# Four max products moved into the pass over the experts' hidden layers of each batch

### What does this kernel compute?

```python
attn = jnp.einsum('bhnd,bhmd->bhnm', q, k) * scale   # + bias in the first attention
attn = jax.nn.softmax(attn, axis=-1)                 # the row maximum is taken off first
out = jnp.einsum('bhnm,bhmd->bhnd', attn, v)
...
h = jax.nn.gelu(jnp.einsum('td,edh->teh', xf, W1) + b1[None], approximate=False)   # 8 experts
y = jnp.einsum('teh,ehd->ted', h, W2) + b2[None]
out = jnp.einsum('ted,te->td', y, mf)                # mf: the best two experts of each token
```

### Which lines change?

In slot 48, behind the products of the second expert (`e == 1`), TensorE now issues four max products, those of the next slots, and the slot's own place takes the fifth. The slots 51, 54, 57 and 60, which hold FY0 to FY3, issue none, so that the lead of the max products goes from 46 to 50 slots in slot 48 and steps back to 46 by slot 60. VectorE's reductions, GpSimd's split of the maxima, the `turn` and the DMA of the maxima follow the new places: in these pairs the `turn` goes from slot 55 to slot 52, and the split from slot 49 to slot 48. No arithmetic changes.

```diff
@@ -53,6 +53,7 @@
 N_ACC = SUPERS // 2
 LEAD = 14
 TURN = 5
+AHEAD = 4
 RING_USES = SUPER + 1
 TILES = 8
 ATTN = SUPERS * SUPER
@@ -297,6 +298,18 @@
     return a, b, q % 2, q % SUPERS // 2
 
 
+def max_tiles(side, n):
+
+
+    def extra(m):
+        for slot in range(m, max(m - 3 * AHEAD, -1), -1):
+            if any(x[0] == "FW" for x in side.get(slot, ())):
+                return AHEAD - (m - slot) // 3
+        return 0
+
+    return range(n + SUPER + LEAD + (extra(n - 1) if n else 0), n + SUPER + LEAD + extra(n) + 1)
+
+
 def before_phase(kind, it):
 
     if kind == "first":
@@ -629,10 +642,9 @@
                 if kind == "first":
                     max_dma(kind, it, n0, 0)
                 for n in range(n_tiles(kind)):
-                    ahead = n + SUPER + LEAD
-                    if ahead % SUPER == TURN:
+                    for ahead in max_tiles(side, n):
                         q = ahead // SUPER - 1
-                        if kind != "last" or q < SUPERS:
+                        if ahead % SUPER == TURN and (kind != "last" or q < SUPERS):
                             max_dma(kind, it, n0, q, last=(kind == "last" and q == SUPERS - 1))
                     for k, stage in enumerate(side[n]):
                         side_stage(stage, found[n, k], n0 + n if kind == "first" or kind == "pair" and 0 < it < B - 2 else 0)
@@ -684,7 +696,7 @@
                                     start=(j == 0), stop=(j == 3))
                 return mm
 
-            def side_stage(stage, n, tile, slot):
+            def side_stage(stage, n, tile, slot, between=()):
                 name, b, k, is_last, *more = stage
                 if name in ("TOKA", "TOKB"):
                     half = name == "TOKB"
@@ -789,6 +801,8 @@
                         for par, half in enumerate(HALVES):
                             eng.matmul(both[par][:, :], MS[half, e, :], MTb[half, :], start=False, stop=True)\
                                 .then_inc(fw_ready, 1)
+                        for where in between if e == 1 else ():
+                            nat(*where)
                     eng.wait_ge(he_ready, at(2 * E * b + 2 * (E - 1)))
                 elif name.startswith("FY"):
                     e = int(name[2:]) - 1
@@ -889,17 +903,19 @@
                 for n in range(n_tiles(kind)):
                     if kind == "first" and n == LATE:
                         eng.wait_ge(s_rest, N_SET[s_rest])
+                    tiles = max_tiles(side, n)
+                    between = [(kind, it, n0, m) for m in tiles[:-1]]
                     for k, stage in enumerate(side[n]):
-                        side_stage(stage, found[n, k], n0 + n, n)
-                    ahead = n + SUPER + LEAD
-                    q = ahead // SUPER
-                    if ahead % SUPER == TURN and (kind != "last" or q <= SUPERS):
-                        turn(n0, q, last=(kind == "last" and q == SUPERS))
+                        side_stage(stage, found[n, k], n0 + n, n, between)
+                    for m in tiles:
+                        if m % SUPER == TURN and (kind != "last" or m // SUPER <= SUPERS):
+                            turn(n0, m // SUPER, last=(kind == "last" and m // SUPER == SUPERS))
                     scores_first = n % HEADS >= 2
                     if scores_first:
                         scores(kind, it, n0, n, side, found)
-                    if kind != "last" or q < SUPERS:
-                        nat(kind, it, n0, ahead)
+                    for m in tiles[len(between):]:
+                        if kind != "last" or m < ATTN:
+                            nat(kind, it, n0, m)
                     if not scores_first:
                         scores(kind, it, n0, n, side, found)
                     if n % HEADS == 1 and n > 1:
@@ -1282,14 +1298,14 @@
                         for ll in range(2):
                             ins = eng.tensor_tensor(WS[:, ll, 0:HID], WS[:, ll, 0:HID], ident, ALU.add)
                         ins.then_inc(s_late, 1)
-                    ahead = n + SUPER + LEAD
-                    q = ahead // SUPER
-                    if ahead % SUPER == TURN and (kind != "last" or q <= SUPERS):
-                        rows_out(n0, q, last=(kind == "last" and q == SUPERS))
-                    if kind != "last" or q < SUPERS:
-                        reduce_tile(n0, ahead)
-                        if ahead % SUPER == SUPER - 1:
-                            super_max(n0, q)
+                    for m in max_tiles(side, n):
+                        q = m // SUPER
+                        if m % SUPER == TURN and (kind != "last" or q <= SUPERS):
+                            rows_out(n0, q, last=(kind == "last" and q == SUPERS))
+                        if kind != "last" or q < SUPERS:
+                            reduce_tile(n0, m)
+                            if m % SUPER == SUPER - 1:
+                                super_max(n0, q)
                     for k, stage in enumerate(side[n]):
                         side_stage(stage, found[n, k])
 
@@ -1432,10 +1448,9 @@
                 for n in range(n_tiles(kind)):
                     if kind == "first" and n == LATE:
                         eng.wait_ge(s_rest, N_SET[s_rest])
-                    ahead = n + SUPER + LEAD
-                    q = ahead // SUPER
-                    if ahead % SUPER == SUPER - 1 and (kind != "last" or q < SUPERS):
-                        split_max(n0, q)
+                    for m in max_tiles(side, n):
+                        if m % SUPER == SUPER - 1 and (kind != "last" or m < ATTN):
+                            split_max(n0, m // SUPER)
                     for k, stage in enumerate(side[n]):
                         side_stage(stage, found[n, k])
 
```

### What does the profiler show before the change?

How to read it: one execution, slowest core, us unless ns; L and a number is a source line. 1 busy time by engine, 2 the same in 40 slices (tenths; PEclk the granted TensorE clock), 3 DMA queues, 4 the chain that set the end, 5 groups by cost and what they waited for, 6 DMA issues and landing times.

```text
span 4206.8 us, 62368 instructions
## 1 busy us (share of the span) xinstructions
PE 3919.8 (93%) x21509; PEld 1301.6 (31%) x21509; DVE 2902.9 (69%) x4956; ACT 2727.7 (65%) x4896; POOL 859.5 (20%) x1263
## 2 busy tenths in 40 slices
PE   6988999999999999999999999999999999999896
PEld 3223323232332323323232332323323233332222
DVE  4866857677675766857677775766857677676661
ACT  0656767667676666767667676666767667676564
POOL 4122212121211312212121211312212121211211
PEclk7999999999999999999999999999999999999998
DMA  5113201212121122201212121122201211111100
GB/s 103 37 31 57 40 20 32 53 37 42 32 41 36 31 42 49 42 19 31 53 37 41 32 41 36 31 41 49 42 19 31 52 38 42 32 31 26 30 2 6
DMA packets 119068, 156.37 MB, mean 37 GB/s; under 512 B 24847, under 2 KB 66575, under 8 KB 118717
## 3 DMA queue, kind: packets, MB, share of 16 engines
q1 hardware_dynamic: 118753, 152.38, 17.7%
HBM read 120.01 MB, written 29.36 MB: 36 GB/s over the span
## 4 chain that ended last, share of the span: by engine, by line
PE 67%; ACT 10%; DVE 8%; issue 7%; POOL 3%; DMA 1%; SPq 1%; POOLq 0%; ACTq 0%; DVEq 0%
PE acc L871 17%; PE st L857 17%; PE nat L837 16%; DVE tile_max L1257 5%; PE side L802 3%; PE side L699 2%; ACT hidden L1032 2%; ACT prob L1061 2%; PE side L676 2%; PE side L788 2%; PE side L756 1%; ACT hidden L977 1%; DVE ln_s L1162 1%; POOL centred L1345 1%; PE side L721 1%
## 5 line engine op out<-in xcount | busy, mean ns | idle before, releaser
L1257 DVE TENSOR_REDUCE tile_max<-nat 128x1 f32<-128x512 f32 x4096 | 2598.2, 684 | 1140.3 <-PE nat L837 1120.4
L1061 ACT ACTIVATE prob<-st 128x512 f32<-128x512 f32 x4096 | 2297.6, 596 | 1332.4 <-PE st L857 1279.3
L857 PE MATMUL st<-q_rows,k_rows 99*128 99x512 bf16 x4096 | 1570.9, 384 | 71.6 <-ACT prob L1061 55.4
L837 PE MATMUL nat<-k_rows,q_rows 96*128 96x512 bf16 x4096 | 1447.5, 385 | 56.2 <-DVE tile_max L1257 40.5
L871 PE MATMUL acc<-prob,v_padded 128*32 128x512 f32 x8192 | 1095.5, 607 | 1.0 <-ACT prob L1061 1.0
L857 PEld LDWEIGHTS st<-q_rows,k_rows 99*128 99x128 bf16 x4096 | 397.9, 97 | 1316.8 <-ACT prob L1061 1035.9
L837 PEld LDWEIGHTS nat<-k_rows,q_rows 96*128 96x128 bf16 x4096 | 401.4, 98 | 595.5 <-DVE tile_max L1257 348.3
L1417 POOL TENSOR_SCALAR max_parts<-neg_max 128x16 bf16<-128x16 f32 x128 | 26.3, 206 | 1664.7 <-DVE neg_max L1264 1204.5
L871 PEld LDWEIGHTS acc<-prob,v_padded 128*32 128x32 f32 x8192 | 161.4, 108 | 338.3 <-issue 278.1
L1342 POOL TENSOR_SCALAR ln_s<-ln_s 128x8 f32<-128x8 f32 x64 | 13.0, 203 | 974.0 <-DVE ln_s L1162 974.0
L802 PE MATMUL side<-hidden,w 128*64 128x512 f32 x512 | 136.5, 616 | 0.0
(11 more groups left out here) (129 smaller groups left out, 2106.7 us busy)
## 6 DMA issues: line engine op xcount, KB each, us to landing
q_rows<-q_scratch SPq DMA_DIRECT2D x576, 64.0 KB
k_rows<-k_scratch SPq DMA_DIRECT2D x192, 192.0 KB
x_rows<-in_x SPq DMA_DIRECT2D x62, 512.0 KB, 6.8
q_scratch<-hidden SPq DMA_DIRECT2D x32, 384.0 KB
k_scratch<-hidden SPq DMA_DIRECT2D x96, 128.0 KB
group_weights<-in_routed SPq DMA_DIRECT2D x64, 129.0 KB, 2.2
q_rows<-max_rows SPq DMA_DIRECT2D x512, 3.0 KB
out_h<-out_rows SPq DMA_DIRECT2D x16, 256.0 KB, 2.1
```

The source lines that it names most:

```text
L837: eng.matmul(NAT[place % len(NAT)][:, :], QA[u][0:K_NAT, h, c:c + P], KA[u][0:K_NAT, h, kh * 512:kh * 512 + 512], start=True, stop=True)\
L857: eng.matmul(ST[n % 2][:, :], KA[u][0:K_ALL, h, t * P:t * P + P], QA[u][0:K_ALL, h, half * 512:half * 512 + 512], start=True, stop=True)\
L1061: eng.activation(prob[:, n % TILES, :], ST[n % 2][:, :], ACT.Exp).then_inc(exp_done, 1)
L1257: eng.tensor_reduce(mx[:, q % 2, j // 8, j % 8 // 2, j % 2:j % 2 + 1], NAT[place % len(NAT)][:, :], AX.X, ALU.max).then_inc(nat_free, 1)
```

### How long did it take before?

| | before |
|---|---|
| median of 3 runs (lowest to highest) | 4210.63 us (4209.2 to 4213.39) |
| the profiled execution: its own time, its span | 4208.61 us, 4206.8 us |
| TensorE (PE) busy | 3919.8 us, 93% of the span |
| VectorE (DVE) busy; one `tile_max` | 2902.9 us, 69%; 684 ns |
| ScalarE (ACT) busy; one `prob` | 2727.7 us, 65%; 596 ns |
| idle of PE ahead of the experts' first-layer products in the `side` banks (L788), all batches | 32.1 us, 30.8 of it until ACT had `hidden` |
| idle of PE ahead of `nat`, all | 56.2 us, 40.5 of it until DVE had `tile_max` |
| idle of PE ahead of `st`, all | 71.6 us, 55.4 of it until ACT had `prob` |
| chain of waits that ended last | PE 67%, ACT 10%, DVE 8%, issue 7% |

### What happened to the run time?

Run time stayed within half a per cent, down by 0.31%.

The changed kernel takes 4196.88 us (median of 8 runs, 4193.03 to 4198.30) against 4209.17 us for the kernel before on the same chip (8 runs, 4204.68 to 4214.78): a ratio of 0.9969, 95% interval 0.9960 to 0.9979. It is faster by 12.3 us. The profiled execution took 4198.3 us with a span of 4196.5 us; TensorE is busy for 3924.6 us of it (94%), VectorE and ScalarE for 2902.3 and 2725.9 us, as before. The chain of waits keeps its shares (PE 67%, ACT 10%, DVE 8%, issue 7%).

The account below looks back on a forecast made before the run. TensorE, busy for 93% of the span, was taken to bound the row of slots. Gains of 0.05 + 0.5 + 0.23 + 0.23 = 1.0 us a batch, 15 us over 15 batches, gave 4196 us, between 4190 and 4205.

Parts of the forecast that it names:

- The hole: Behind the second expert: ScalarE's Gelu table load leaves TensorE idle 1.64 us; the four max products need 1.3 us.
- The feared case: Behind the second expert: four products go one by one with their reductions, 4.3 us, ending at 4235 us; slower: 0.05.
- Slots 51 to 53, from FY0 to FY1: Around slot 53: the product left out only widens the exponential wait, the turn (about 0.17 us) moves in; gain 0.05 us.
- Slots 54 to 56, from FY1 to FY2: These lose a max product, the turn and a VectorE wait; some 0.2 us returns as exponential wait; gain 0.5 us.
- Slots 57 and 60: Slots filled by TensorE, each losing a max product: gain 0.23 us each.
- The sum: Gains at the slots that lose a product total 1.0 us for a batch, 15 us for the 15 batches.
- later stages: Stages after the slots hang on them, so the gain of 1.0 us for a batch should stay.

### Why the prediction held, and the step that missed

The kernel became 12.3 us faster (4209.2 to 4196.9 us) because TensorE, which the row of slots hangs on, had a hole of 1.64 us in every pass over the experts' hidden layers, and four max products (the untransposed score tiles, whose row maxima VectorE takes) now stand in it. They cost nothing there: from the first expert to the third 4.06 us before and after. The four slots behind that issue none (51, 54, 57 and 60, with the first four output products, FY0 to FY3) make the row from FY0 to FY4 0.91 us shorter in each of 15 passes, 13.7 us in all. The run that moved the four products two experts on, behind the fourth, where TensorE had 0.19 us of idle time, and left all else as changed, took 4215.1 us against 4211.1 us for the kernel before in the same series: the pass grew by 1.24 us and ate the gain.

- **The hole.** The prediction said that ScalarE's load of the Gelu table opens it, and that the four products need 1.3 us of its 1.64. The trace bears out the first: ahead of the fifth expert, where no table is loaded, TensorE was idle for 0.19 us only. The second was set too low: from the first of the four to the next expert it is about 1.5 us, measured behind the fourth expert, where there was no hole. The fourth product starts 1.18 us after the first (1.07 was put) and the next expert 0.32 us after it (0.23 was put). With the 0.31 us by which the first of the four follows the expert's last product that makes 1.81 of the 2.02 us between the starts. So they fit, with about 0.2 us to spare. Three found free banks and the fourth waited for a reduction (0.35 us), as was said. The feared case, each product waiting for the reduction of the one before, did not come, as three banks were free.
- **Slots 51 to 53, from FY0 to FY1: the step that failed.** The prediction gave 0.05 us of gain, on the ground that the product that goes only widens a wait and the turn that comes takes 0.17 us. The stretch grew by 0.06 us. The term that was mis-sized is the turn (the small product that transposes the split maxima): 0.17 us is only the distance from its start to the next product. It also starts 0.32 us after the score product ahead of it, where a max product starts after 0.22. In all it puts 0.32 + 0.17 - 0.22 = 0.27 us into the row, more than the 0.22 us that the max product had taken. The first half held: with the product of slot 51 left out and the turn kept in its old slot the stretch gained 0.01 us. So the gain of 0.05 us did not follow even from a turn of 0.17 us: by the same reading such a turn, inside the widened wait, would have left the stretch as it was.
- **Slots 54 to 56, from FY1 to FY2.** Predicted 0.5 us, measured 0.53. The terms were named rightly: a product, the turn and a wait for VectorE go, and a wait for the exponential takes their place. What the runs add is that the terms do not sum. The product left out alone, with the turn in its old slot (two max products moved in place of four), brought 0.47 us; the turn moved away alone, with the product in place (the four slots that issue none, and so the turn, placed otherwise: six slots later and in slot 51), brought 0.52 us; both together 0.53 us, since the weight load of the score product of slot 56 then waits (0.53 us) for the exponential of slot 54.
- **Slots 57 and 60.** Predicted 0.23 us each, measured 0.22 each: TensorE fills these slots, and they give back what the product took.
- **The sum.** 1.0 us for a pass was forecast and 0.91 measured; the stretch with the misjudged turn is 0.11 us of it, and the other terms were off by 0.03 us and less. Over 15 passes that is 13.7 us in the trace and 12.3 us between the medians, where 15 us were forecast. That the median (4196.9 us) came within 1 us of the 4196 forecast is in part luck: the kernel before measured 4210.6 us when the forecast was made and 4209.2 us beside the changed kernel. From the start of the first pass to that of the fourteenth the row is 0.84 us shorter for each pass, so later stages took back 0.07 us of a pass at most.

### What carries over to other kernels?

When the bounding engine is busy for 93% of the span, look for the place where it waits for a fixed delay of another engine, here a table load, and move work there that hangs on nothing in the wait; then see that the work's own buffers (three banks here) let it through at once. The hole itself is the other place to look: ScalarE stood idle for 0.95 us directly ahead of the load, until TensorE had the first expert; whether the load could go into that time was not tried. What the move is worth is read at the places that the work leaves: a place that the bounding engine fills gives back the work's time, a place where another chain ends last gives back next to nothing, and two things taken from the same place need not sum (0.47 and 0.52 us alone, 0.53 together). Intervals between marks that recur in every pass tell 0.05 us apart, where the run times of the same kernel spread over several us.

### What did the runs show of the hardware?

A small product between two large ones can cost more than its length tells. The turn has 128 columns, a quarter of a max product's, and takes more of the row: from the score product ahead of it to the product behind it are 0.49 us, 0.27 more than the 0.22 without it, where a max product adds 0.22. In the run in which only two products were moved, its weight load and the product start together, 0.23 us after the end of the load before; what holds that load back was not tried. The longer distance is not peculiar to the turn: in the same run an output product, too, starts 0.30 us behind a score product (1048.32 to 1048.62), where score and max products follow each other at 0.22. In the run that put the turn between an output product and a score product it cost only 0.17 us.

The change of ScalarE's table, here from Gelu back to the exponential, costs little more than the load itself takes. The timeline of after, at the end of the pass:

```profile
1042.68 1.27 ACT L1048 ACTIVATE hidden<-st,b 128x512 f32<-128x512 f32 x2
...
1044.11 1.28 ACT L1077 ACT_TABLE_LOAD   x1 [0.15 <-ACT hidden L1048]
...
1045.40 1.68 ACT L1077 ACTIVATE prob<-st 128x512 f32<-128x512 f32 x3
```

From the end of the last Gelu (1043.95) to the first exponential it is 1.45 us, of which the load is 1.28. The Trainium skill, page "ScalarE: Activation LUTs", section "What ACT_TABLE_LOAD costs", puts the load at about 1283 ns and adds about 1380 ns of drain, 2.66 us for every switch to a different set. The trace agrees on the load (1.28 us); the whole switch takes 1.45 us here, and the measurement decides.
